# Attention and mixture of experts on eight cores: a reordered front with full-row constant products, and the last expert's hidden rows weighted ahead of its second layer

**Trace summary.** The page is one execution under the profiler, slowest core; times in us unless marked ns, Lnnn a source line. Parts: engine busy times, 40 slices in busy tenths (PEclk is TensorE's granted clock), DMA queues, the critical chain, the costliest instruction groups (busy, mean ns, idle before and its releaser), DMA issues.

```text
span 52.6 us, 790 instructions; the slowest of 8 cores (51.9 to 52.7 us)
## 1 busy us (share of the span) xinstructions
PE 44.8 (85%) x235; PEld 36.5 (69%) x235; DVE 30.4 (58%) x105; ACT 31.4 (60%) x68; POOL 36.0 (68%) x49
## 2 busy tenths in 40 slices
PE   2999699999998956599999789999999999997000
PEld 2999466998758845499965368787788787885000
DVE  3639505567045346737963996049574878958820
ACT  4500790492046497791499999999999998000000
POOL 1900079999999999999992000929999986786700
PEclk9999999999999999755999999999999999999999
DMA  0497999984000000000000002553999100000022
GB/s 0 174 242 98 308 287 305 361 299 181 6 0 12 0 0 0 0 0 0 0 6 0 13 0 92 76 171 132 354 377 349 44 0 12 0 0 0 6 97 103
DMA packets 2501, 5.40 MB, mean 103 GB/s; under 512 B 288, under 2 KB 960, under 8 KB 2240
## 3 DMA queue, kind: packets, MB, share of 16 engines
q1 hardware_dynamic: 2496, 5.34, 32.4%
HBM read 5.06 MB, written 0.28 MB: 102 GB/s over the span
## 4 chain that ended last, share of the span: by engine, by line
PE 68%; DVE 10%; DMA 8%; issue 2%; SPq 2%; POOL 1%; ACT 1%; DVEq 1%
PE bank L751 8%; DMA wk_sb<-wkT 8%; PE bank L755 7%; PE bank L752 7%; PE bank L788 6%; PE bank L785 6%; PE bank L784 6%; PE bank L675 4%; PE bank L668 4%; PE bank L719 2%; DVE hidden_lo L582 2%; PE bank L662 2%; DVE weighted_y L589 2%; PE bank L714 2%; PE bank L636 2%
## 5 line engine op out<-in xcount | busy, mean ns | idle before, releaser
L421 ACT ACTIVATE hidden_hi<-bank,smalls_sb 128x512 fp32r<-128x512 f32 x16 | 12.3, 771 | 1.9 <-PE bank L755 1.9
L283 POOL TENSOR_TENSOR w_lo<-w_sb,w_hi 128x512 fp32r<-128x512 f32 x8 | 10.2, 1271 | 0.6
L582 DVE TENSOR_TENSOR hidden_lo<-bank,hidden_hi 128x512 fp32r<-128x512 f32 x12 | 8.0, 682 | 3.3 <-ACT bank L423 3.2
L751 PE MATMUL bank<-xn_hi,w_hi 128*128 128x512 f32 (+1 forms) x20 | 8.7, 433 | 1.1 <-ACT xn_hi L412 0.6
L307 POOL TENSOR_TENSOR hidden_lo<-hidden,hidden_hi 128x512 fp32r<-128x512 f32 x4 | 5.2, 1296 | 6.1 <-ACT hidden L423 6.1
L423 ACT ACTIVATE bank<-bank,smalls_sb 128x512 f32<-128x512 f32 x12 | 8.8, 736 | 0.0
L313 POOL TENSOR_TENSOR acc<-acc,weighted_y 128x512 f32<-128x512 f32 x6 | 7.8, 1292 | 1.0 <-DVE weighted_y L589 0.8
L589 DVE SCALAR_TENSOR_TENSOR weighted_y<-bank,smalls_sb,combine_all 128x512 f32<-128x512 f32 (+1 forms) x9 | 6.2, 690 | 2.6 <-DMA combine_all<-combine_dram 1.5
L752 PE MATMUL bank<-xn_hi,w_lo 128*128 128x512 f32 (+1 forms) x20 | 7.5, 377 | 0.0
L755 PE MATMUL bank<-xn_lo,w_hi 128*128 128x512 f32 (+1 forms) x20 | 7.4, 378 | 0.0
L785 PE MATMUL bank<-hidden_hi,w_lo 128*128 128x512 f32 (+1 forms) x18 | 6.6, 369 | 0.0
(11 more groups left out here) (118 smaller groups left out, 79.0 us busy)
## 6 DMA issues: line engine op xcount, KB each, us to landing
combine_all<-combine_dram SPq DMA_DIRECT2D x8, 256.0 KB, 7.5
w_sb<-w1T SPq DMA_DIRECT2D x1, 1024.0 KB, 7.9
w_sb<-w2T SPq DMA_DIRECT2D x1, 1024.0 KB, 10.1
x_sb<-x_tok SPq DMA_DIRECT2D x2, 256.0 KB, 3.0
out<-acc SPq DMA_DIRECT2D x2, 128.0 KB, 1.8
w_attn_sb<-w_attn SPq DMA_DIRECT2D x1, 192.0 KB, 4.5
smalls_sb<-smalls SPq DMA_DIRECT2D x1, 80.0 KB, 4.3
wk_sb<-wkT SPq DMA_DIRECT2D x1, 64.5 KB, 4.4
```

What stands on the lines that cost most here:

```text
L283: g.tensor_tensor(lo[:, part(n)], whole[:, part(n)], hi[:, part(n)].bitcast(F32), ALU.subtract)\
L421: A.activation(hidden_hi[:, i, c, :], h, ACT.Gelu, bias=bias).then_inc(s["hi_done"], 1)
L582: V.tensor_tensor(hidden_lo[:, i, c, :], h_ps[i % 3][c][:, :], hidden_hi[:, i, c, :].bitcast(F32), ALU.subtract)\
L751: T.matmul(dst, w1_hi[:, chunk(i, c)], xn2_hi[:, t], start=True, stop=False)
```

**Starting point.**

| | before |
|---|---|
| median of 3 runs (lowest to highest), us | 54.46 (53.85 to 54.61) |
| profiled execution's own time, us | 54.41 |
| span of its slowest core (core 3), us | 52.7 |
| spans of the eight cores, us | 51.9 to 52.7 |
| mean granted clock: cores 3 and 7; the other six | 0.968, 0.967; 0.992 to 0.997 |
| busy on core 3: PE, DVE, ACT, POOL, us | 44.8, 30.4, 31.4, 36.0 |
| chain that ended last: PE, DVE, DMA | 68%, 10%, 8% |

**Computes.**

```python
# linear attention, 16 heads of 8, on h = layernorm(x)
qf, kf = elu(q) + 1, elu(k) + 1                   # q, k, v = h @ wq.T, h @ wk.T, h @ wv.T
k_sum = kf.sum(over tokens); kv = kf^T v          # per batch and head
x = x + ((qf @ kv) / (qf . k_sum + 1e-6)) @ wo.T + bo
# experts on h = layernorm(x)
logits = h @ router_w.T
combine = softmax(top-2 logits), 0 elsewhere      # tokens x 8
hmid_e = gelu(h @ w1[e].T + b1[e])                # exact gelu
y_e = hmid_e @ w2[e].T + b2[e]
x = x + sum_e combine[:, e] * y_e
```

**Change tried.**

`WARM` falls from 10 to 6 warming matmuls. The constant that starts the accumulations is now the product of a 128-row constant 1/128 and a 128-row constant 1 (before: one row of ones times one row of ones), and the four for the keys come ahead of the warming matmuls. All eight token transposes stand ahead of the key weight product; the products for the query, value and router weights come behind the key products, and the one with the output weights behind the queries. The banks of these products are assigned anew. For the last expert, ACT applies gelu once in place, DVE multiplies the result by the combine weights, ACT copies it into `hidden_hi` and DVE forms the remainder; its bias term is added to expert 2's contribution, and expert 6's contribution takes in its `y`. DVE does the final two additions of each half, and POOL's halves go.

```diff
-    WARM = 10
+    WARM = 6
...
-        one_row = sb("one_row", [1, HW], BF16)
+        unit = sb("unit", [P, 1], BF16)
+        share = sb("share", [P, 1], BF16)
...
-        wkc_ps, wqvc_ps, cr_ps = bank[5][:, 0:D], bank[5][:, D:3 * D], bank[5][:, 3 * D:3 * D + E]
-        xT_ps = [bank[b][:, 0:2 * P] for b in (3, 6, 1, 0)]
-        rstd_ps = [bank[b][:, 2 * P:4 * P] for b in (3, 6, 1, 0)]
+        wkc_ps, wqvc_ps, cr_ps = bank[1][:, 2 * P:3 * P], bank[0][:, 2 * P:4 * P], bank[0][:, 0:E]
+        xT_ps = [bank[b][:, 0:2 * P] for b in (6, 1, 0, 5)]
+        rstd_ps = xT_ps
         k_ps = [bank[b][:, 0:2 * D] for b in (4, 7, 2, 3)]
-        q_ps, woc_ps = [bank[b][:, 0:2 * P] for b in (5, 2)], bank[6][:, 0:WX]
-        knT_ps, ksum_ps, kvT_ps = bank[1][:, 0:D], bank[0][:, 0:D], bank[3][:, 3 * P:3 * P + D]
+        q_ps, woc_ps = [bank[b][:, 0:2 * P] for b in (6, 1)], bank[3][:, 0:WX]
+        knT_ps, ksum_ps, kvT_ps = bank[5][:, 0:D], bank[0][:, 0:D], bank[2][:, 2 * P:2 * P + D]
...
+        LOADS = [0, 1, 2, LAST, 3, 4, 5, 6]
...
-            for e in range(E):
+            for e in LOADS:
...
-            pool.wait_ge(s["weighed"], E - 1)
-            pool.wait_ge(s["added"], E - 1)
-            for h in range(2):
-                t = cols(2 * h, 2)
-                g.tensor_tensor(acc[:, t], acc[:, t], weighted_y[:, E - 2, t], ALU.add).then_inc(s["added_half"], 1)
...
             A.activation(wkc[:, :], wkc_ps, ACT.Copy).then_inc(s["wkc_done"], 1)
+            scales(1)
             token_columns(2)
             token_columns(3)
-            scales(1)
             exp_keys(0)
-            act.wait_ge(s["cr_ps_done"], 1)
-            A.activation(center_router[:, D:WX], cr_ps, ACT.Copy).then_inc(s["cr_done"], 1)
             exp_keys(1)
-            act.wait_ge(s["wqvc_ps_done"], 1)
-            A.activation(wqvc[:, :], wqvc_ps, ACT.Copy).then_inc(s["wqvc_done"], 1)
             exp_keys(2)
             exp_keys(3)
+            act.wait_ge(s["wqvc_ps_done"], 1)
+            act.wait_ge(s["cr_ps_done"], 1)
+            A.activation(wqvc[:, :], wqvc_ps, ACT.Copy).then_inc(s["wqvc_done"], 1)
+            A.activation(center_router[:, D:WX], cr_ps, ACT.Copy).then_inc(s["cr_done"], 1)
...
-            for i, c in chunks[1:]:
+            for i, c in chunks[1:-FC]:
                 gelu(i, c)
+
+            for c in range(FC):
+                act.wait_ge(s["h_done"], LAST * FC + c + 1)
+                h = h_ps[LAST % 3][c][:, :]
+                A.activation(h, h, ACT.Gelu, bias=smalls_sb[:, B1 + LAST * FC + c:B1 + LAST * FC + c + 1]).then_inc(s["gelu_done"], 1)
+            for c in range(FC):
+                act.wait_ge(s["hidden_weighed"], c + 1)
+                copy(hidden_hi[:, LAST, c, :], h_ps[LAST % 3][c][:, :]).then_inc(s["hi_done"], 1)
...
+            V.memset(share[:, :], 1.0 / P)
+            V.memset(unit[:, :], 1.0).then_inc(s["unit_set"], 1)
...
-            dve.wait_ge(s["woc_ps_done"], 1)
-            V.tensor_copy(woc_router[:, :], woc_ps).then_inc(s["woc_done"], 1)
...
             V.tensor_tensor(kvT_heads[:, :], kvT_ps, head_mask[:, :], ALU.mult).then_inc(s["kvT_done"], 1)
+            dve.wait_ge(s["woc_ps_done"], 1)
+            V.tensor_copy(woc_router[:, :], woc_ps).then_inc(s["woc_done"], 1)
...
+            def weigh_hidden(c):
+                dve.wait_ge(s["gelu_done"], LAST * FC + c + 1)
+                dve.wait_ge(comb_in[LAST], 16)
+                h = h_ps[LAST % 3][c][:, :]
+                V.tensor_tensor(h, h, combine_all[:, LAST, :], ALU.mult).then_inc(s["hidden_weighed"], 1)
+
             def lo(i, c):
-                dve.wait_ge(s["gelu_done"], i * FC + c + 1)
+                if i == LAST:
+                    dve.wait_ge(s["hi_done"], i * FC + c + 1)
+                else:
+                    dve.wait_ge(s["gelu_done"], i * FC + c + 1)
...
-                                       combine_all[:, e, t], ALU.add, ALU.mult).then_inc(s["weighed"], 1)
-
-            def add_half(h):
-                n = E - 1 + h
-                e, t = OUTPUTS[n]
-                dve.wait_ge(s["weighed"], n + 1)
-                dve.wait_ge(s["added_half"], h + 1)
-                V.tensor_tensor(acc[:, t], acc[:, t], weighted_y[:, e, t], ALU.add)\
+                                       combine_all[:, e, t], ALU.add, ALU.mult).then_inc(s["bias_base" if n == 2 else "weighed"], 1)
+
+            def last_bias():
+                dve.wait_ge(comb_in[LAST], 16)
+                dve.wait_ge(s["bias_base"], 1)
+                V.scalar_tensor_tensor(weighted_y[:, 2, :], combine_all[:, LAST, :], smalls_sb[:, B2 + LAST:B2 + LAST + 1],
+                                       weighted_y[:, 2, :], ALU.mult, ALU.add).then_inc(s["weighed"], 1)
+
+            def finish(h):
+                n = LAST + h
+                t = OUTPUTS[n][1]
+                dve.wait_ge(s["y_done"], n + 1)
+                dve.wait_ge(s["weighed"], LAST)
+                V.tensor_tensor(weighted_y[:, LAST - 1, t], y_ps[n][:, t], weighted_y[:, LAST - 1, t], ALU.add).then_inc(s["last_sum"], 1)
+                dve.wait_ge(s["last_sum"], h + 1)
+                dve.wait_ge(s["added"], LAST)
+                V.tensor_tensor(acc[:, t], acc[:, t], weighted_y[:, LAST - 1, t], ALU.add)\
                     .then_inc(s[("halves_first", "halves_second")[h]], 1)
...
             weigh(2)
+            last_bias()
             lo(6, 0)
             weigh(3)
             lo(6, 1)
-            lo(7, 0)
+            weigh_hidden(0)
+            weigh_hidden(1)
             weigh(4)
-            lo(7, 1)
-            for n in range(5, E):
-                weigh(n)
-            weigh(E)
-            add_half(0)
-            add_half(1)
+            lo(LAST, 0)
+            lo(LAST, 1)
+            weigh(5)
+            weigh(6)
+            finish(0)
+            finish(1)
...
-                T.matmul(dst, one_row[:, 0:P], one_row[:, 0:dst.shape[1]], start=True, stop=False)
-
+                T.matmul(dst, share[:, :].broadcast_to([P, P]), unit[:, :].broadcast_to([P, dst.shape[1]]), start=True, stop=False)
+
+            pe.wait_ge(s["unit_set"], 1)
+            for n in range(4):
+                ones_first(k_ps[n])
...
             token_columns(1)
-            pe.wait_ge(s["wk_in"], 16)
-            pe.wait_ge(s["center_set"], 1)
-            T.matmul(wkc_ps, center, wk_sb[:, 0:D], start=True, stop=True).then_inc(s["wkc_ps_done"], 1)
             pe.wait_ge(s["x_other_in"], 16)
             token_columns(2)
             token_columns(3)
-            pe.wait_ge(s["row_set"], 1)
-            ones_first(k_ps[0])
-            ones_first(k_ps[1])
-            ones_first(k_ps[2])
+            pe.wait_ge(s["wk_in"], 16)
+            pe.wait_ge(s["center_set"], 1)
+            pe.wait_ge(s["xT_done"], 2)
+            T.matmul(wkc_ps, center, wk_sb[:, 0:D], start=True, stop=True).then_inc(s["wkc_ps_done"], 1)
...
-            pe.wait_ge(s["xT_done"], 2)
             pe.wait_ge(s["rstd1_done"], 1)
             spread_scales(0)
+            pe.wait_ge(s["wkc_done"], 1)
             spread_scales(1)
-            pe.wait_ge(s["wkc_done"], 1)
+            keys(0)
+            ones_first(q_ps[0])
+            pe.wait_ge(s["xsT_done"], 2)
+            ones_first(q_ps[1])
+            pe.wait_ge(s["rstd1_done"], 2)
+            pe.wait_ge(s["xT_done"], 3)
+            spread_scales(2)
+            pe.wait_ge(s["xT_done"], 4)
+            spread_scales(3)
+            keys(1)
+            keys(2)
+            keys(3)
             pe.wait_ge(s["w_attn_in"], 16)
             T.matmul(wqvc_ps, center, w_attn_sb[:, 0:2 * D], start=True, stop=True).then_inc(s["wqvc_ps_done"], 1)
-            keys(0)
-            ones_first(k_ps[3])
-            pe.wait_ge(s["xT_done"], 4)
-            pe.wait_ge(s["rstd1_done"], 2)
-            spread_scales(2)
-            spread_scales(3)
             pe.wait_ge(s["small_in"], 16)
             T.matmul(cr_ps, center, smalls_sb[:, ROUTER:ROUTER + E], start=True, stop=True).then_inc(s["cr_ps_done"], 1)
-            keys(1)
-            pe.wait_ge(s["cr_done"], 1)
-            T.matmul(woc_ps, wo_sb, center_router[:, :], start=True, stop=True).then_inc(s["woc_ps_done"], 1)
-            keys(2)
-            keys(3)
             key_input_sum(0)
-            pe.wait_ge(s["wqvc_done"], 1)
-            ones_first(q_ps[0])
             key_input_sum(1)
             key_input_sum(2)
-            ones_first(q_ps[1])
             key_input_sum(3)
 
             def queries(h):
                 T.matmul(q_ps[h], wqc, xsT[:, cols(2 * h, 2)], start=False, stop=True).then_inc(s["q_ps_done"], 1)
 
+            pe.wait_ge(s["wqvc_done"], 1)
             queries(0)
...
             queries(1)
+            pe.wait_ge(s["cr_done"], 1)
+            T.matmul(woc_ps, wo_sb, center_router[:, :], start=True, stop=True).then_inc(s["woc_ps_done"], 1)
```

(6 more changed lines are left out.)

**Forecast.** TensorE was taken to bound the front and the expert stage. From 54.46 us, 1.3 for the front and 0.3 for the end gave 52.9; with a possibly shorter scalar-engine queue of small waits, 52.8 us, range 51.8 to 53.9.

**Outcome.** The kernel now needs 4.8% less time.

The changed kernel takes 52.06 us (median of 4 runs, 51.43 to 52.36), the kernel before in the same comparison 54.3 us. The ratio is 0.952, 95% interval 0.944 to 0.959: 2.6 us gained (2.2 to 3.0), where 1.7 had been forecast.

The account below looks back on a forecast made before the run.

Parts of the forecast that it names:

- both places: The front, from the key weights' landing at 6.21 us to the last key sum, and the expert stage: TensorE bounds them.
- what follows the front moves forward whole: Behind the front: the rest is latency and moves forward whole, GpSimd's weight splits start earlier too; no size of its own.
- The transposes start a microsecond earlier: Front: eight warming passes fewer remove 1.85 us, four constants put ahead give 0.8 back; transposes start about 1 us earlier.
- The front's term: Chain behind 6.21 us: four transposes (0.44), key constants (0.43, 0.21) and output weights' product (0.23) leave it, 1.3 us gained.
- The end's term: End: GpSimd's halves (1.41 us) go, its expert 5 add comes 0.7 later, three vector operations replace two; 0.3 us gained.
- The way to a slower kernel: Behind 6.21 us: shorter warming leaves TensorE at half speed 3 us longer, adding 3.0, 55.9 us; chance slower by over 2% 0.07.

**Why the prediction fell short: the direction was right, two terms were too small.**

The main cause of the gain is the front: TensorE's stretch from the key weights' product to the copy of the key sums `knT` shrank from 8.62 to 6.67 us on an undisturbed core, with the same start (6.29 and 6.22 us), and the copy comes 1.6 us earlier on the mean of all profiled kernels with each front. The second is the end, where the time from the last matmul to the last addition fell from 1.97 to 1.20 us. The forecast was 52.8 us (51.8 to 53.9), from 1.3 us for the front and 0.3 for the end. Measured were 52.06 us by the median and a ratio of 0.952, which is 2.6 us (2.2 to 3.0) and puts the kernel at 51.7 us, just under the range.

**That TensorE bounds both places, and that what follows the front moves forward whole:** right. From the `knT` copy to the last matmul it was 33.00 us before and 33.06 after.

**The transposes start a microsecond earlier:** right, 5.40 to 4.39 us, with 0.82 us for the four constants put ahead. The forecast took 0.21 us for each of them from a single constant in the middle of the front, at the higher rate of TensorE; that it fits at the lower rate is luck, since at the higher rate two full-row constants side by side take 0.22 us together. It gave the earlier start no term of its own and treated it as slack, which holds only for the time of the key weights' product. With ten warming matmuls put back into the changed kernel that product starts at 7.25 us instead of 6.22, and the time is 52.6 us, the ratio 0.976 instead of 0.952. The shorter warming is what lets all eight transposes go ahead of the landing of the key weights.

**The front's term, 1.3 us:** too small by 0.3. It counted only the passes taken out of the stretch, by durations at the higher rate. On the cores that were already fast in the kernel before, the stretch took 8.24 us, 1.6 more than the 6.67 of the changed kernel. The forecast put at nothing what happened to the passes that stay: the two query constants took 0.21 us each, one row of ones and apart from each other, and take 0.22 together now, with full rows and side by side; the sixteen passes of the key sums took 2.18 and take 1.89. These 0.5 us are partly given back elsewhere in the stretch (the key products take 2.24 instead of 2.09). That the rows are part of it is shown: with one-row constants in the changed kernel the stretch took 6.93 to 6.98 us at the higher rate instead of 6.66 to 6.74. Why the key sums got shorter was not tried apart. On other cores TensorE was still at its lower rate when the stretch began (0.79 us for the key weights' product on core 1, 0.49 after), and there 1.95 were gained. The forecast read one core and took its rate for that of all eight: on that core the own transposes took 0.65 us, on five of the others 1.06.

**The end's term, 0.3 us:** this is the step that failed. It reckoned with three operations of 0.5 to 0.6 us for the vector engine, after two additions in 1.19 us in the trace, and with GpSimd's last full addition 0.7 us later. But the two additions in that row are unlike: the first took 0.86 us, beside a GpSimd addition for 0.57 of them, and the second 0.41, with GpSimd idle. Without GpSimd each takes 0.42 to 0.43, and behind the last matmul only two such operations remain. And GpSimd's last full addition, 0.4 later against the last matmul, ended at 45.79 us, before the vector engine was free to use it at 45.93. Measured 0.77. With GpSimd's additions moved to the vector engine and nothing weighted ahead it was 0.35; the other 0.42 came with the rest of the new end, where the bias and weight of the last expert no longer stand behind its second layer and two additions less are left. The Trainium skill ("SBUF — State Buffer", section "Who interferes with whom") says that a vector instruction with two inputs in SBUF contends with a GpSimd instruction that reads it; by that rule the addition beside GpSimd should be the slower one, and the trace agrees (0.86 against 0.41).

**The way to a slower kernel, TensorE left at its lower rate behind 6.2 us:** it didn't happen in the changed kernel, but the mechanism is real and was the largest effect in this study. Six warming matmuls in the kernel before, and nothing else, made it 4.2 us slower by the ratio (58.7 us): TensorE waited 1.0 to 1.5 us for the key weights on the five cores that were caught, and on three of them it stayed at the lower rate until about 17 us. The forecast's price for it, 3.0 us for three more microseconds at half speed, is twice what follows from its own figures, as three microseconds at half speed lose 1.5; on one of these three cores about 11 us at the lower rate cost 4.9 (13.18 us for the stretch instead of 8.24). What protects the changed kernel is shown only in part. With one-row constants it takes 52.9 us, with the key weights' product ahead of the other half's transposes 53.0, each with the rest of the new front; so each is worth 0.8 to 0.9 us by medians, and neither alone brings back the loss of 4.2. Whether the four constants help by standing ahead of the warming was not tried apart. The Trainium skill ("TensorE: Matmul & The Clock Gate", section "Part 1: The HAM clock gate") calls 1.2 GHz the default, which activity releases, and the moment of release variable from run to run; the traces agree, with passes of 128 columns at 0.21 us and later 0.11, and the release before 7, near 12 or near 17 us in one launch of one kernel.

**How the parts add up:** on the traces the front gives 1.6 us and the end 0.77, together 2.4. In the times, the cores whose granted clock didn't fall behind 20 us had a mean span of 51.70 us in the kernel before, 50.24 with the new front alone, 50.90 with the new end alone and 49.36 with both: 1.5, 0.8 and 2.3, so the parts add up. The medians of the whole give 2.2 and its ratio 2.6 (from 2.2). The parts' own ratios give 1.3 and 0.5, which is less; a fall of the granted clock costs its core 1.0 us in either kernel and comes on none to four cores of most runs, and the slowest core sets the time. Whether this makes the difference was not tested, and what brings the fall about stays open.

**What to carry to other kernels.**

Cutting warm-up work is safe only together with what keeps TensorE fed up to the next landing: the same cut lost 4.2 us where a wait of 1.0 to 1.5 us followed it, and gained where other transposes filled that wait. Before using a duration from a row, ask what ran beside it, and whether the row is a mean: two additions "of 0.6 us" were one of 0.86 beside GpSimd and one of 0.41 without. Count also the passes that stay, when their neighbours change. And on eight cores read a front's rate on all of them, because the slowest sets the time.

**What the runs showed of the hardware.**

- A granted clock of 1.00 in the records doesn't mean the higher rate: at the start of every kernel, and until about 17 us on three cores with the warming cut alone, passes of 128 columns took 0.21 us with 1.00 granted, and 0.11 us later.
- After an idle time of 1.39 us TensorE came back at the higher rate (0.49 us for the two passes at 6.82 us) and was at the lower one by 8.56 us, 1.7 us later, with a granted clock of 0.50 from 9 to 12 us. On another core of the same launch it stood idle for 1.62 us and kept the higher rate.
- Constant products over one row instead of 128 took the same 1.03 us for four, but the warming behind them started at 1.97 instead of 1.83 us, the stretch with two more of them took 6.93 to 6.98 instead of 6.66 to 6.74 us at the higher rate, and the kernel took 52.86 instead of 52.06 us.
- An addition of 256 columns with both inputs in SBUF took 0.86 us on the vector engine when a GpSimd addition ran beside its first 0.57 us, and 0.41 to 0.43 us with GpSimd idle.
